# The causal mask laid into the score banks by ScalarE copies in place of TensorE products, with new engine orders

### What does this kernel compute?

```python
xn = layernorm(x)                                   # x: (4, 256, 256)
q = rope(einsum('bim,ghmd->bghid', xn, w_aq))       # G = 4 groups, H = 4 heads, D = 128
k = rope(einsum('bim,gmd->bgid', xn, w_ak))
v = einsum('bim,gmd->bgid', xn, w_av)
s = einsum('bghid,bgjd->bghij', q * c, k * c)       # c = D ** -0.25
s = s - 1e30 * (i < j)                              # causal mask
o = einsum('bghij,bgjd->bghid', softmax(s), v)
attn = einsum('bghid,ghdm->bim', o, w_ao)
h = silu(xn @ w_gate) * (xn @ w_up)                 # (4, 256, 1024)
ffn = keep_2_of_4_by_magnitude(h) @ w_down
out = x + attn + ffn
```

### Which lines change?

For every group but the very first, ScalarE copies the mask from SBUF into the score banks (`lay_mask`), after its own exponentials have read them. TensorE waits for that copy and accumulates the scores on what lies there. The call lists of all engines and the order of the weight loads are rewritten around this.

```diff
+        mask = sb("mask", [P, 2, P])
@@ vector
+                dve.memset(mask[:, 0], 0.0)
+                dve.tensor_copy(mask[:, 1], causal_t)
@@ scalar
+            def lay_mask(it, g, tiles=(0, 1)):
+                if isinstance(it, int) and it == 0 and g == 1:
+                    act.wait_ge(const_ready, 1)
+                n = it * G + g
+                if 0 in tiles:
+                    act.wait_ge(p_exp, n * TT - 1)
+                    act.copy(s0.rearrange("p (h k) -> p h k", h=H), over_heads(mask[:, 1], H)).then_inc(mask_ready, 1)
+                if 1 in tiles:
+                    act.wait_ge(p_exp, n * TT)
+                    act.copy(s1.rearrange("p c (h k) -> p (c h) k", k=T),
+                             over_heads(mask[:].rearrange("p c k -> p (c k)"), H)).then_inc(mask_ready, 1)
@@ tensor, scores
-                    wait_count(pe, p_exp, it, G * TT, g * TT - 1)
-                    pe.matmul(s0.rearrange("p (h k) -> p h k", h=H), ident_b[:], over_heads(causal_b[:], H),
-                              start=True, stop=False)
+                    laid = not isinstance(it, int) or it * G + g > 0
+                    if laid:
+                        wait_count(pe, mask_ready, it, G * TT, g * TT - 1)
+                    else:
+                        pe.matmul(s0.rearrange("p (h k) -> p h k", h=H), ident_b[:], over_heads(causal_b[:], H),
+                                  start=True, stop=False)
...
-                    wait_count(pe, p_exp, it, G * TT, g * TT)
+                    if laid:
+                        wait_count(pe, mask_ready, it, G * TT, g * TT)
...
-                        pe.matmul(diagonal, ident_b[:], over_heads(causal_b[:], 2), start=True, stop=False,
-                                  skip_group_check=True)
+                        if not laid:
+                            pe.matmul(diagonal, ident_b[:], over_heads(causal_b[:], 2), start=True, stop=False,
+                                      skip_group_check=True)
@@ weights
-    LOADS = [K_W, O0_W, Q0_W, GATE0_W, Q1_W, UP0_W, V_W, UP1_W, GATE1_W, Q2_W, O2_W, Q3_W, O1_W, O3_W]
+    LOADS = [K_W, O0_W, Q0_W, GATE0_W, UP1_W, UP0_W, Q2_W, Q1_W, V_W, GATE1_W, O2_W, Q3_W, O1_W, O3_W]
@@ scalar, batch
-                exponentials(it, 0)
+                exponentials(it, 0, (0,))
+                lay_mask(it, 1, (0,))
+                exponentials(it, 0, (1,))
                 table_of("silu_and_others")
-                silu(it, 0, (0, 1))
-                p_high(it, 0, (0,))
+                silu(it, 0, (0,))
+                lay_mask(it, 1, (1,))
                 queries_high(it, 1)
+                silu(it, 0, (1,))
                 heads_high(it - 1, 3, (0,))
-                values_high(it)
-                p_high(it, 0, (1,))
                 table_of("exp_and_others")
                 exponentials(it, 1, (0,))
-                p_high(it, 0, (2,))
+                p_high(it, 0, (0,))
+                values_high(it)
+                lay_mask(it, 2, (0,))
+                p_high(it, 0, (1, 2))
+                heads_high(it - 1, 3, (1,))
                 exponentials(it, 1, (1,))
...
@@ tensor, batch
                 gate_and_up(it, 0, (0, 1))
+                scores(it, 1, (0,))
                 transpose_p(it, 0, (0, 1))
-                scores(it, 1, (0,))
                 values(it)
+                project_heads(it - 1, 3, (0,))
                 scores(it, 1, (1,))
...
+                transpose_p(it, 1, (0,))
                 scores(it, 2, (0,))
-                transpose_p(it, 1, (0, 1))
+                transpose_p(it, 1, (1,))
+                queries(it, 3)
                 scores(it, 2, (1,))
-                queries(it, 3)
-                project_heads(it, 0)
                 transpose_p(it, 1, (2,))
-                project_down(it, 0, (0,))
+                project_heads(it, 0, (0,))
                 weigh_values(it, 1, (0,))
-                project_down(it, 0, (1,))
+                project_heads(it, 0, (1,))
+                project_down(it, 0)
                 gate_and_up(it, 1, (0, 1))
+                gate_and_up(it, 1, (2, 3))
                 weigh_values(it, 1, (1,))
-                gate_and_up(it, 1, (2, 3))
```

More of the change, by code:

```diff
@@ L44, in layer_program @@
     GATE_W, UP_W = [GATE0_W, GATE1_W], [UP0_W, UP1_W]
-    LOADS = [K_W, O0_W, Q0_W, GATE0_W, Q1_W, UP0_W, V_W, UP1_W, GATE1_W, Q2_W, O2_W, Q3_W, O1_W, O3_W]
-    HI_ON_SCALAR = [K_W, O0_W, Q0_W, GATE0_W, UP0_W, V_W, Q1_W, GATE1_W, O2_W, Q3_W, UP1_W, Q2_W, O1_W, O3_W]
+    LOADS = [K_W, O0_W, Q0_W, GATE0_W, UP1_W, UP0_W, Q2_W, Q1_W, V_W, GATE1_W, O2_W, Q3_W, O1_W, O3_W]
+    HI_ON_SCALAR = [K_W, O0_W, Q0_W, GATE0_W, UP1_W, UP0_W, Q1_W, Q2_W, V_W, GATE1_W, O2_W, Q3_W, O1_W, O3_W]
     LO_ON_VECTOR = [K_W, GATE0_W, V_W]
-    LO_ON_POOL = [O0_W, Q0_W, UP0_W, Q1_W, O2_W, GATE1_W, Q2_W, UP1_W, Q3_W, O1_W, O3_W]
+    LO_ON_POOL = [O0_W, Q0_W, UP0_W, Q1_W, O2_W, GATE1_W, Q2_W, Q3_W, UP1_W, O1_W, O3_W]
     IN_STAGE, IN_WD_0, IN_WD_1, IN_INV_0, IN_INV_1, IN_MAG, IN_HID, IN_HEADS, IN_P1 = range(9)
@@ L155, in layer_program @@
         p_exp = sem("p_exp")
+        mask_ready = sem("mask_ready")
         row_inverted = sem("row_inverted")
@@ L296, in first_batch @@
             def first_batch():
+                load_identity()
                 load_x(0)
                 load(K_W)
-                load_identity()
+                load_tables()
                 load(O0_W)
-                load_tables()
                 load(Q0_W)
                 load(GATE0_W)
-                load_x(3)
[L305 to L309, removed]
+                load(UP1_W)
+                load(UP0_W)
+                load(Q2_W)
+                load_x(2)
+                load(Q1_W)
+                load(V_W)
+                load_x(1)
+                load_x(3)
                 load(GATE1_W)
-                load_x(2)
-                load(Q2_W)
                 load(O2_W)
@@ L318, in first_batch @@
                 spread_inverses(0, 1)
+                load(O3_W)
                 spread_inverses(0, 2)
-                load(O3_W)
             def batch(it):
@@ L324, in batch @@
                 spread_inverses(it, 0)
+                store(it - 1)
                 spread_inverses(it, 1)
-                store(it - 1)
                 spread_inverses(it, 2)
@@ L386, in first_batch @@
                 split_lo(UP0_W)
+                rotary_sums(0, 2)
                 split_lo(Q1_W)
-                rotary_sums(0, 2)
-                inverse_root(1)
                 split_lo(O2_W)
@@ L393, in first_batch @@
                 split_lo(Q2_W)
+                split_lo(Q3_W)
                 split_lo(UP1_W)
-                split_lo(Q3_W)
                 rotary_sums(0, 6)
+                heads_low(0, 0, (0,))
                 keys_low(0)
-                heads_low(0, 0)
+                heads_low(0, 0, (1,))
+                split_lo(O1_W)
+                inverse_root(1)
                 rotary_sums(0, 8)
-                split_lo(O1_W)
                 queries_low(0, 3)
-                heads_low(0, 1)
+                heads_low(0, 1, (0,))
                 split_lo(O3_W)
+                heads_low(0, 1, (1,))
             def batch(it):
@@ L412, in batch @@
                 rotary_sums(it, 4)
+                heads_low(it - 1, 3, (0,))
                 queries_low(it, 1)
-                heads_low(it - 1, 3)
+                heads_low(it - 1, 3, (1,))
                 rotary_sums(it, 6)
@@ L514, in first_batch @@
                 split_hi(GATE0_W)
+                split_hi(UP1_W)
                 split_hi(UP0_W)
+                split_hi(Q1_W)
+                split_hi(Q2_W)
                 split_hi(V_W)
-                split_hi(Q1_W)
+                table_of("silu_and_others")
+                silu(0, 0, (0,))
                 keys_high(0)
                 split_hi(GATE1_W)
-                table_of("silu_and_others")
-                silu(0, 0, (0, 1))
+                silu(0, 0, (1,))
                 split_hi(O2_W)
@@ L524, in first_batch @@
                 exponentials(0, 0)
+                lay_mask(0, 1, (0,))
+                p_high(0, 0, (0,))
+                lay_mask(0, 1, (1,))
+                p_high(0, 0, (1,))
                 split_hi(Q3_W)
[L526 to L529, removed]
                 values_high(0)
+                exponentials(0, 1, (0,))
+                lay_mask(0, 2, (0,))
                 p_high(0, 0, (2,))
-                exponentials(0, 1)
-                heads_high(0, 0, (0,))
+                exponentials(0, 1, (1,))
                 table_of("silu_and_others")
                 silu(0, 0, (2, 3))
+                heads_high(0, 0, (0,))
+                lay_mask(0, 2, (1,))
+                p_high(0, 1, (0,))
+                heads_high(0, 0, (1,))
                 magnitudes(0, 0)
-                split_hi(O1_W)
-                heads_high(0, 0, (1,))
-                p_high(0, 1, (0,))
+                p_high(0, 1, (1,))
```

(151 more changed lines are left out.)

### What did one profiled run look like?

One profiled execution on the slowest core, in us unless ns is written; L12 is line 12 of the kernel. 1 busy time (PEld: TensorE's weight loads), 2 busy tenths in 40 slices (PEclk: granted clock), 3 DMA queues, 4 the chain that ended last, 5 costly groups with the idle time before them and its releaser, 6 DMA issues.

```text
span 317.6 us, 6161 instructions
## 1 busy us (share of the span) xinstructions
PE 298.2 (94%) x2153; PEld 273.0 (86%) x2154; DVE 244.4 (77%) x449; ACT 184.8 (58%) x452; POOL 151.7 (48%) x117
## 2 busy tenths in 40 slices
PE   8558798999899999999999999999999999999895
PEld 3557586999799999999999999999999999999784
DVE  4798594966997876986997876986997876985851
ACT  2567946666643667657543667657543667657530
POOL 1797897164483427334183427234183427234033
PEclk9999999999999999999999999999999999999999
DMA  7986334113030020203030020303020010302021
GB/s 224 332 233 188 106 75 107 50 35 102 2 64 8 3 68 18 86 0 68 0 59 9 3 65 18 83 0 68 0 67 1 2 66 17 84 0 71 0 68 35
DMA packets 23231, 19.73 MB, mean 62 GB/s; under 512 B 2992, under 2 KB 21936, under 8 KB 23216
## 3 DMA queue, kind: packets, MB, share of 16 engines
q1 hardware_dynamic: 23216, 19.53, 22.7%
HBM read 18.22 MB, written 1.31 MB: 61 GB/s over the span
## 4 chain that ended last, share of the span: by engine, by line
PE 69%; DVE 8%; DMA 8%; ACT 7%; POOL 5%; issue 2%; ACTq 0%; DVEq 0%; SPq 0%
PE banks L917 17%; PE banks L918 17%; PE banks L919 17%; PE banks L1064 7%; PE banks L1027 5%; PE banks L993 3%; DMA inv_row<-inverse_rows 3%; DMA wd<-in_L_attn_w_ao_dram 2%; PE banks L924 2%; DMA stage<-in_L_attn_w_ao_dram 2%; ACT L472 2%; POOL wo_lo L347 2%; DVE pt_lo L718 1%; ACT p L467 1%; POOL wu_lo L350 1%
## 5 line engine op out<-in xcount | busy, mean ns | idle before, releaser
L378 POOL TENSOR_TENSOR ot_lo<-heads_t,ot_hi 128x512 fp32r<-128x512 f32 x32 | 42.4, 1328 | 56.8 <-ACT ot_hi L485 56.6
L361 POOL TENSOR_TENSOR qt<-qt,rot 128x512 f32<-128x512 f32 x32 | 40.9, 1293 | 54.9 <-DVE qt L685 54.9
L467 ACT ACTIVATE p<-banks,neg_max 128x256 f32<-128x256 f32 x64 | 29.8, 493 | 27.6 <-PE banks L1027 15.3
L718 DVE TENSOR_TENSOR pt_lo<-banks,pt_hi 128x512 fp32r<-128x512 f32 x48 | 32.2, 683 | 13.1 <-ACT pt_hi L478 13.1
L917 PE MATMUL banks<-xt_hi,wq_hi 128*128 128x256 f32 x128 | 36.1, 282 | 2.7 <-POOL wq_lo L350 2.7
L917 PE MATMUL banks<-wo_hi,ot_hi 128*128 128x256 f32 x128 | 37.2, 291 | 0.5 <-POOL ot_lo L378 0.4
L918 PE MATMUL banks<-wo_lo,ot_hi 128*128 128x256 f32 x128 | 36.0, 281 | 0.0
L919 PE MATMUL banks<-wo_hi,ot_lo 128*128 128x256 f32 x128 | 35.9, 280 | 0.0
L919 PE MATMUL banks<-xt_hi,wq_lo 128*128 128x256 f32 x128 | 35.6, 278 | 0.0
L918 PE MATMUL banks<-xt_lo,wq_hi 128*128 128x256 f32 x128 | 35.5, 278 | 0.0
L478 ACT CAST pt_hi<-banks 128x512 fp32r<-128x512 f32 x48 | 28.1, 595 | 11.9 <-PE banks L1027 11.6
(11 more groups left out here) (124 smaller groups left out, 939.8 us busy)
## 6 DMA issues: line engine op xcount, KB each, us to landing
inv_row<-inverse_rows SPq DMA_DIRECT2D x16, 512.0 KB, 5.0
x_sb<-in_L_attn_x_dram SPq DMA_DIRECT2D x4, 256.0 KB, 5.9
wd<-in_L_ffn_w_gate_dram SPq DMA_DIRECT2D x2, 512.0 KB, 5.9
inv_row<-in_L_attn_w_aq_dram SPq DMA_DIRECT2D x2, 512.0 KB, 7.0
wd<-in_L_ffn_w_down_dram SPq DMA_DIRECT2D x1, 1024.0 KB, 4.9
stage<-in_L_attn_w_ao_dram SPq DMA_DIRECT2D x2, 512.0 KB, 5.2
out_dram<-x_sb SPq DMA_DIRECT2D x4, 256.0 KB, 2.2
p<-in_L_attn_w_ak_dram SPq DMA_DIRECT2D x1, 512.0 KB, 4.3
```

The lines of the kernel that those rows point to most:

```text
L361: pool.tensor_tensor(target, target, rot[:, i], ALU.add).then_inc(rope_done, 1)
L378: pool.tensor_tensor(ot_lo[:, t], heads_t[:, t], ot_hi[:, t].bitcast(F32), ALU.subtract).then_inc(o_ready, 1)
L467: e = act.activation(p1[:, h], s1[:, h // 2, h % 2 * T:(h % 2 + 1) * T], ACT.Exp, bias=neg_max[:, 1, h:h + 1], accum_out=row_sum[:, g % 2, ...
L718: dve.tensor_tensor(pt_lo[:, j], tp[(5 * g + j) % 2].rearrange("p (h q) -> p h q", h=H), pt_hi[:, j].bitcast(F32), ALU.subtract).then_inc( ...
```

### What were the times without the change?

| | before |
|---|---|
| time, median of 3 runs | 318.07 us (317.13 to 318.31) |
| time of the profiled execution | 319.41 us |
| its span | 317.6 us |
| TensorE busy | 298.2 us (94%) |
| VectorE busy | 244.4 us (77%) |
| ScalarE busy | 184.8 us (58%) |
| GpSimd busy | 151.7 us (48%) |
| longest wait of TensorE in the first 100 us | 3.1 us, for the low half of an up weight |
| TensorE clock granted | full in nearly all of the span |

### What was expected?

TensorE was taken to bound the loop: 15 groups x 0.46 = 6.9 us off 318.1 gives 311.2, plus 0.5 us for short waits makes 311.7 us likeliest, with start and tail at nothing. The range was 308.5 to 315.0 us.

### What happened to the run time?

Faster: a run takes 2.8% less time than it did.

| | before | after |
|---|---|---|
| time, median of 4 runs | 317.82 us (317.13 to 318.31) | 308.75 us (308.52 to 308.81) |
| ratio, with its 95% interval | | 0.9715 [0.9694, 0.9735] |
| span of the profiled execution | 317.6 us | 306.7 us |
| TensorE busy | 298.2 us | 292.5 us |
| ScalarE busy | 184.8 us | 206.0 us |

The kernel is 9.1 us faster; 6.4 was forecast. The two profiled spans differ by more, 10.9 us, since the profiled run of before (319.41 us) was slower than each of its four timed runs. TensorE's busy time fell by 5.7 us and its idle time, span less busy, from 19.4 to 14.2 us. So two gains show in the traces, and the forecast's sum had only the first.

The account below looks back on a forecast made before the run.

Parts of the forecast that it names:

- TensorE bounds the loop, so a product removed is worth its issue interval: Loop, 100 to 160 us: TensorE busy all 60.00 us, so each removed product saves its issue interval unless new waits appear.
- 0.46 us a group: Mask products on TensorE: 0.22 us for the large one plus 2 x 0.12 for the small, 6.9 us over 15 groups.
- short waits: Mask copies delay casts that transposes and heads wait for; 0.5 us taken back from the gain.
- ScalarE has room by its load, and the new orders hide the delay: Loop: copies add about 5 us, making ScalarE 41 of 60 us; scores start later or copies earlier to hide delayed casts.
- way to the other side: TensorE idles 2 us in each of four batches behind late casts, start loses 1: 320 us; slower by over 0.5%, 0.04.
- 1 us lost at the start to the weights' new order: Start of the kernel, within the 320 us case: the reordered weights cost 1 us.
- Start and tail are reordered too, with as much moved up as back, and I give them nothing: Start and tail of the kernel: their reordering was given no gain or loss, 0 us.

### Why was the prediction right in direction, and where its sum was short?

**The main cause has two parts.** Laying the mask by ScalarE's copies is worth 5.6 us: with the mask products put back on TensorE and everything else new, the kernel took 314.39 us against 308.75 (4.9 us by their ratios to the kernel before, as they ran on different chips). The new order of the first batch is worth 4.2 us: put alone into the kernel before, it gave 314.49 us against 318.70. Together they are 9.8 us, and the measured difference is 9.1; the kernel before varied by 0.9 us between the chips used. The two can be added only in this order, the first batch under the products and then the copies.

**TensorE bounds the loop, so a product removed is worth its issue interval: right.** TensorE was busy for 60.00 of 60 us before and after. The forecast was 0.46 us a group, 6.9 us for 15 groups, less 0.5 us for short waits; 5.6 was measured. The price was right: set side by side, the traces with and without the mask products part by 0.46 to 0.48 us at each group of the loop. The waits were priced too low. Each of the three batches behind the first takes back some 0.4 us in short gaps before the gate products and the heads' projection, and in the last stage one group's 0.46 us are lost besides, because the kernel ends there in a chain over VectorE, ScalarE and a 5.0 us broadcast of the inverted sums, and not in TensorE's products. So the 12 groups of these stages gave 4.0 us and not 5.5. In the first stage the traces differed by 0.4 us before the first mask, which no mask explains.

**ScalarE has room by its load, and the new orders hide the delay: right, and the orders matter more than the forecast said.** With the copies laid right behind the exponentials and every other call in its old place, the kernel took 323.25 us, 4.6 us more than before, although ScalarE was busy for only 43.3 of 60 us. A copy of 1.02 us delayed the cast of the heads, GpSimd's low half, and TensorE by 0.68 us, the largest of several such waits. The new loop orders bring nothing by themselves (0.1 us with the products kept), but under the copies they bring 5.0 us: with the new loop and the old first batch the kernel took 318.21 us. That is still only the time of the kernel before; it takes the new first batch as well to turn the loss into a gain. The forecast had named such waits as its way to the other side, with 320 us, and its last term there, 1 us lost at the start to the weights' new order, has the wrong sign: that order gained.

**"Start and tail are reordered too, with as much moved up as back, and I give them nothing": this step failed.** It is the term that was mis-sized: for the start it was 0 where 4.2 us were measured. The tail is worth the nothing that it was given: with the products kept, the last stage took 92.6 us in the old orders and 92.4 in the new. The profile before showed the room: TensorE idled for 13.5 of the first 80 us, and ScalarE was busy for 5.46 of 10 us between 20 and 30 and for 9.97 between 30 and 40. The new order casts the second up weight and the third query weight, 3.1 us of ScalarE's time, while it would wait for later weights. With these two casts alone moved back, the kernel after went from 308.75 to 312.22 us. The order of the weights alone, put into the kernel before, gave 1.8 us (318.01 to 316.26, ratio 0.9938 with an interval of 0.9882 to 0.9994). In the traces that order alone makes the first batch as short as the whole new start does (65.1 and 65.6 us, 69.4 before), but the next batch stays at 72.9 us and does not reach 71.6. So the order of the weights is a part of the cause, of a size between 0.2 and 3.8 us, and what gives the rest among the other calls of the five engines was not separated.

**The two parts are not independent.** The old first batch under the copies took 318.21 us, 9.5 us more than the new one, while under the products the difference is 4.2. The old start had ScalarE full from 30 to 40 us, and the first mask copies, 1.6 us, went on top of that; the third query weight came 1.4 us later and TensorE waited 2.0 us for it in place of 0.4, and later 1.9 us for the hidden values. In the traced run the granted clock fell to 0.50 for some 3 us behind each of these waits, where the kernel before had 1.00, and each fall cost this trace about 1.6 us more; this run took 320.69 us, 2.5 over the median, and one with nearly full clock 317.22. So the copies cost 5.3 us more with the old start than a sum of two separate gains would say, and the waits and the clock behind them are what the trace shows for it.

The time, 308.75 us, lies at the lower edge of the range of 308.5 to 315.0, and the forecast of 311.7 was 2.95 us too high. That it is in the range at all is in part luck: 4.2 us that had no term in the sum were partly made up by copies worth 5.6 (or 4.9) us and not 6.4.

### What carries over to other kernels?

Price work taken off a full engine by the distance between starts, and work put on another engine by the stretch in which it lands: copies on an engine that was busy for only 43 of 60 us cost more than they freed until the loop's calls were rewritten around them. Read the start of a kernel in windows of its own; an engine that waits for loads in one window and is full in the next may be able to take casts forward, and 3.1 us of casts gave 3.5 us here. Look at the granted clock behind each new wait: in the start that did not suit the copies it fell twice to half. When a diff changes what is done and the order together, do not set the order to zero: put either half alone and see.

### What was not expected of the hardware?

No row contradicts what the forecast assumed of the chip. ScalarE wrote whole banks of PSUM out of SBUF with a table repeated over the heads at the pace of its casts out of PSUM (594 and 598 ns for 512 columns). The clock fell in the first batch in some traces and not in others: the granted clock from 10 to 20 us was 0.74 after, 0.83 with the products in the new orders and 1.00 before, behind waits of TensorE of 2.8, 3.5 and 2.4 us for the first query weight, and in these it was 1.00 again from 30 us on. A fall this early did not show in the time: the four timed runs of the kernel after had mean granted clocks of 0.989, 0.994, 0.994 and 1.000 and took 308.52, 308.81, 308.73 and 308.78 us. A later fall shows in a trace: with the old first batch under the copies, from 44.7 us on, products of 256 columns started every 0.21 us in place of 0.12, with no other wait between them.

The Trainium skill, "PSUM — Partial Sum Buffer", section "The four PSUM rules", says that a write by ScalarE leaves untouched the bits that make a later product add or overwrite, so that a product without the start flag adds to such data only where the bits are set, as an earlier product leaves them. By that rule the first group's products would be what prepares the banks for all later copies; no row of a trace here shows these bits.
